# The half blocks of Wo: loaded at head 0 and split ahead of head 4 in the attention stage of a decoder kernel

## The chip, the cores and the metric

The kernel runs on one core of one Trainium2 chip. The metric is the device time of the whole program in microseconds. Three runs of the kernel before took 2469.93 to 2472.96 us, with a median of 2471.3 us.

## The reference, cut to what matters

Three sublayers follow each other, each with a residual and a layer norm: a gated network whose smaller half of gate values is zeroed, cross attention against a context, and a linear layer with 4 bit weights. There are 16 batches of 112 tokens of width 1024. The context has 375 rows for each batch. The change lies in the second sublayer:

```
q = (query @ Wq)  -> 32 heads of 32;  k, v = (context @ Wk, Wv) -> 8 heads of 32, each used by 4 query heads
probs = softmax(q k^T / sqrt(32));  out = probs @ v
x = layernorm(x + out @ Wo)          # Wo: 1024 x 1024, float32
```

## The kernel before, in words

Five passes run one after the other: `make_identities`, `context_pass` (keys and values), `gated_query_pass` (the gated network and the queries), `attend_pass` (scores, exponentials, probabilities times values), and `finish_pass` (the product with Wo, the second norm, the last linear layer and the third norm). Precise float32 products are made of two parts: a rounded copy `hi`, and a low part `lo` that is the original minus `hi`. TensorE then multiplies each of them.

The change is in `attend_pass` (L1298 to L1673). It walks over 16 batches n, and in each over 8 key heads. A head here is a key head with its four query heads, 448 columns in all. Its context is cut into three pieces of 125 rows, so a batch has 24 steps x = 3 h + t. The text counts heads from 0 to 7, so the fifth head is head 4 and the seventh is head 6. The global number of a head is g = 8 n + h.

Each engine has its own written-out order, and semaphores tie them together:

- TensorE (L1605 to L1673): step x makes the scores of head h, piece t (L1632), into one of two PSUM tiles. It then multiplies the probabilities of the head three places earlier (LAG = 3) with the values (L1651). The first three of the six products of a head use `e_hi`, the last three use `e_lo`, and so the wait for `e_lo` of head g - 3 comes at the second step of head g. Head 3 is the one head in `FULL`: it is multiplied in full float32 (L1645) and has no `hi` and no `lo`. After most steps comes a pair of products for the row maxima of the next batch (L1617, 16 pairs in a batch, two PSUM tiles in turn).
- ScalarE (L1482 to L1536): one exponential for each step (L1497), the `hi` copies of heads 1, 2 and 4 (L1504), the copy of each head's result out of PSUM (L1511), the negated maxima (L1487), and the rounded copy of a half block of Wo, `split_w` (L1513 to L1515). An exponential of head g waits until the low part of head g - 4 is made, as that frees its buffer.
- VectorE (L1538 to L1603): the maxima of the next batch (L1545, 16 in a batch) and the `hi` parts of heads 0, 5, 6 and 7 (L1559). In batches 4, 8 and 12 a reciprocal (L1565) comes in addition, at step 22.
- GpSimd, or POOL (L1457 to L1480): the low parts `e_lo` of all heads but head 3 (L1477), through three buffers, and the low part of the half blocks of Wo (L1464).
- SyncE issues every DMA from one queue (L1393 to L1455). In each batch it fetches queries and keys of the following two batches in four parts, puts the maxima, fetches the values of the next batch at head 7, stores results at heads 1, 3, 5 and 7, and loads the half blocks of Wo (`load_w`, L1420).

Wo is brought in as 16 half blocks of 128x512, through two raw buffers `wo_raw`. `w_parts(n)` (L1331) says which batch handles which: batch 0 takes two, batches 1 to 14 one each, batch 15 none. Two constants place this work:

```python
    W_LOAD_AT, W_SPLIT_AT = 3, 6                 # L1319
                    if h == W_LOAD_AT:           # L1440, SyncE: load_w(k)
                if g % KV == W_SPLIT_AT:         # L1469, POOL: split_w(k) ahead of the low part of this head
                    if x == KT * W_SPLIT_AT + 2: # L1528, ScalarE: split_w(k) at the third step of this head
```

POOL's `split_w` waits for ScalarE's copy of the same half block, and ScalarE's waits for the load. A load into a raw buffer waits for POOL's split of the half block two places earlier.

Of the kernel before, what the change touches and what calls it, by code (L numbers as in the profile page):

```python
# [1297 lines left out]
def attend_pass(nc, cy, kd, vd, qd, w_o, wo_hi, wo_lo, ident_f, od, rd):  # L1298
# [17 lines left out]
    HI_DVE = tuple(h for h in range(KV) if h not in HI_ACT + FULL)  # L1316
    LO_POOL = tuple(h for h in range(KV) if h not in FULL)
    NE, NHI, NLO, NO = 4, 3, 3, cy.NO
    W_LOAD_AT, W_SPLIT_AT = 3, 6  # L1319
    V_AT = 7  # L1320
    FIRST = 10
    LO_LAST = (2, 5, 7)
# [585 lines left out]
def build(nc, a, out):  # L1908
    kd = nc.dram_tensor("k_scratch", (B, NQK, 2, HD, 2, CP), F32, kind="Internal").ap()
    vd = nc.dram_tensor("v_scratch", (B, KN, KT * KV * VW), F32, kind="Internal").ap()  # L1910
    qd = nc.dram_tensor("q_scratch", (G, GB, NQK, 2, HD, REP, 2, S), F32, kind="Internal").ap()
    yd = nc.dram_tensor("y_scratch", (G, KD, P, T), F32, kind="Internal").ap()
    y1d = nc.dram_tensor("y1_scratch", (B, S, D), F32, kind="Internal").ap()
    w3d = nc.dram_tensor("w3_scratch", (P, KD, D), BF16, kind="Internal").ap()
    od = nc.dram_tensor("o_scratch", (B, KV, 2, HD, REP, S), F32, kind="Internal").ap()
    rd = nc.dram_tensor("r_scratch", (KV, REP, NT), F32, kind="Internal").ap()
    with ExitStack() as ctx:
        m = Bufs(nc, ctx, "id", Carry.IDENT)
        ident_f = m.sb("ident_f", [P, P], F32)
        ident_b = m.sb("ident_b", [P, P], BF16)  # L1920
        cy = Carry(nc, ctx)
        q_v = qd.rearrange("g b f s d j m q -> (g b) f (s d) (j m q)")
        k_v = kd.rearrange("b m s d v c -> b m (s d) (v c)")
        make_identities(nc, ident_f, ident_b)
        context_pass(nc, cy, a["ctx_t"], a["w_kv"], a["q_weight"], a["q_scale"], a["q_zero"], ident_f, ident_b, kd, vd, w3d,
                     a["x_t"], a["w_gu"])
        gated_query_pass(nc, cy, a["x_t"], a["w_gu"], a["w_d"], a["w_d_tail"], a["x_tok"], a["w_q"], ident_f, ident_b, yd,
                         y1d, qd, q_v, k_v, vd)
        m = Bufs(nc, ctx, "wo", Carry.WO)
        wo_hi = m.sb("wo_hi", [P, KV, D], F32R)  # L1930
        wo_lo = m.sb("wo_lo", [P, KV, D], F32R)
        attend_pass(nc, cy, k_v, vd, q_v, a["w_o"], wo_hi, wo_lo, ident_f, od, rd)
        finish_pass(nc, cy, od, rd, y1d.rearrange("b s d -> (b s) d"), w3d, wo_hi, wo_lo, ident_f,
                    out.rearrange("b s d -> (b s) d"))
# [46 lines left out]
```

## Time and profile before

| | us |
|---|---|
| median of three runs | 2471.3 |
| the profiled execution, its own time | 2470.96 |
| its span from the first to the last instruction | 2468.8 |
| the stage `attend_pass` in the trace | about 1851 to 2235 |

The busy shares of the whole span are TensorE 97%, VectorE 51%, ScalarE 42% and POOL 57%. They are averages over passes with different limits. In a row of a timeline the first number is the start in us from the span's start, the second the length in us, then come the engine, the line, the operation, output<-input by the program's names, and in brackets the idle time of the engine ahead of it with what ended it. A row with x2 or more merges neighbours of one kind. PE is TensorE's multiplying, PEld its weight loads, SPq the DMA queue of SyncE, and DVE and ACT are VectorE and ScalarE.

### The profile page before, as it was taken

The page shows a single profiled execution, that of the slowest core. Times are in us where ns is not written, and L with a number is a line of the kernel's source. Part 1 is how long each engine was busy: PE and PEld are TensorE (multiplying, and loading weights), DVE is VectorE, ACT ScalarE, POOL GpSimd, SP SyncE. Part 2 cuts the span into 40 slices and gives each one's busy share as a digit, 9 for nine tenths or more (in the row PEclk, how much of TensorE's full clock was granted, in tenths as well). Part 3 has the DMA queues.
Part 4 walks back from the last instruction along what each step waited for, and adds up shares of the span by engine and source line. Part 5 has one row for each costly group of instructions (what it writes and reads, how often), then busy time and mean ns, then how long its engine had stood idle before and what let it go on. Part 6 is the DMA issues. An engine that isn't in the chain of part 4 may idle for free. (4 is left out here: it accounts for less than half of the span.)

```text
span 2468.8 us, 33266 instructions
## 1 busy us (share of the span) xinstructions
PE 2405.6 (97%) x12861; PEld 2100.1 (85%) x12874; DVE 1267.3 (51%) x1779; ACT 1046.6 (42%) x1539; POOL 1405.3 (57%) x634
## 2 busy tenths in 40 slices
PE   9999999999999999999999999999999999988998
PEld 8999999988999989999889998899986666656775
DVE  3872302872006950039620169335538888875665
ACT  2111244633336333346333373323328888882111
POOL 5343254875546855448654468445438999992221
PEclk9999999999999999999999999999999999999999
DMA  6565543334332333323343333379986777667673
GB/s 201 176 193 167 188 136 103 95 125 129 117 101 97 119 115 119 114 94 111 117 129 117 103 103 110 101 212 285 291 226 177 187 195 204 180 171 179 175 174 90
DMA packets 255983, 371.76 MB, mean 151 GB/s; under 512 B 127152, under 2 KB 179376, under 8 KB 255568
## 3 DMA queue, kind: packets, MB, share of 16 engines
q1 hardware_dynamic: 255824, 369.61, 50.7%
q8 instruction: 103, 1.69, 0.3%
q14 instruction: 56, 0.46, 0.1%
HBM read 290.15 MB, written 78.70 MB: 149 GB/s over the span
## 5 line engine op out<-in xcount | busy, mean ns | idle before, releaser
L1001 POOL TENSOR_TENSOR gp_w_lo<-cy_raw,gp_w_hi 128x1024 fp32r<-128x1024 f32 (+2 forms) x299 | 721.3, 2413 | 605.2 <-ACT gp_w_hi L876 604.7
L189 PE MATMUL gp_acc<-gp_x_hi,gp_w_hi 128*128 128x448 f32 x1504 | 558.6, 371 | 2.6 <-ACT gp_row L927 2.5
L190 PE MATMUL gp_acc<-gp_x_lo,gp_w_hi 128*128 128x448 f32 x1504 | 550.3, 366 | 0.0
L191 PE MATMUL gp_acc<-gp_x_hi,gp_w_lo 128*128 128x448 f32 x1504 | 550.1, 366 | 0.0
L876 ACT CAST gp_w_hi<-cy_raw 128x1024 fp32r<-128x1024 f32 (+2 forms) x300 | 307.1, 1026 | 309.0 <-PE gp_acc L191 303.5
L1477 POOL TENSOR_TENSOR ap_e_lo<-ap_e,ap_e_hi 125x1344 fp32r<-125x1344 f32 x109 | 332.5, 3080 | 28.7 <-ACT ap_e_hi L1504 16.2
L189 PEld LDWEIGHTS gp_acc<-gp_x_hi,gp_w_hi 128*128 128x128 f32 x1504 | 283.1, 188 | 25.9 <-ACT gp_row L927 4.0
L191 PEld LDWEIGHTS gp_acc<-gp_x_hi,gp_w_lo 128*128 128x128 f32 x1504 | 283.0, 188 | 22.1
L190 PEld LDWEIGHTS gp_acc<-gp_x_lo,gp_w_hi 128*128 128x128 f32 x1504 | 283.3, 188 | 20.8
L487 DVE TENSOR_REDUCE gp_sel_unit<-gp_keys 112x4 f32<-112x2048 f32 x4 | 9.1, 2286 | 544.4 <-ACT gp_keys L888 544.4
L189 PE MATMUL gp_acc<-gp_h_hi,gp_w_hi 128*128 128x448 f32 (+1 forms) x704 | 265.8, 377 | 8.4 <-DVE gp_h_lo L1064 5.6
L191 PE MATMUL gp_acc<-gp_h_hi,gp_w_lo 128*128 128x448 f32 (+1 forms) x704 | 257.3, 365 | 0.0
L190 PE MATMUL gp_acc<-gp_h_lo,gp_w_hi 128*128 128x448 f32 (+1 forms) x704 | 256.9, 365 | 0.0
L1545 DVE TENSOR_REDUCE cy_n_max<-ap_p_s 112x2 f32<-112x750 f32 x240 | 220.1, 936 | 27.8 <-PE ap_p_s L1617 25.7
L1497 ACT ACTIVATE ap_e<-ap_p_t 125x448 f32<-125x448 f32 x384 | 205.1, 545 | 67.5 <-PE ap_p_t L1632 62.2
L336 POOL TENSOR_TENSOR cp_c_lo<-cp_c_raw,cp_c_hi 128x1504 fp32r<-128x1504 f32 x32 | 110.8, 3485 | 144.9 <-ACT cp_c_hi L305 144.9
L480 DVE TENSOR_SCALAR_CACHE_REDUCE gp_keep<-gp_keys,gp_sel_bound 112x2752 bf16<-112x2752 f32 (+1 forms) x56 | 158.2, 2867 | 63.9 <-ACT gp_keys L888 61.6
L894 ACT ACTIVATE gp_act<-gp_acc 128x448 f32<-128x448 f32 x84 | 45.7, 544 | 273.5 <-PE gp_acc L191 273.5
L1632 PE MATMUL ap_p_t<-cy_qs,cy_ks 98*125 98x448 f32 x384 | 155.8, 407 | 1.1 <-ACT ap_e L1497 0.6
L189 PEld LDWEIGHTS gp_acc<-gp_h_hi,gp_w_hi 128*128 128x128 f32 (+1 forms) x704 | 132.2, 188 | 22.8 <-DVE gp_h_lo L1064 6.8
L191 PEld LDWEIGHTS gp_acc<-gp_h_hi,gp_w_lo 128*128 128x128 f32 (+1 forms) x704 | 132.1, 188 | 11.0
L190 PEld LDWEIGHTS gp_acc<-gp_h_lo,gp_w_hi 128*128 128x128 f32 (+1 forms) x704 | 132.5, 188 | 9.2
(207 smaller groups left out, 4318.1 us busy)
## 6 DMA issues: line engine op xcount, KB each, us to landing
cy_raw<-in_w_gu SPq DMA_DIRECT2D x172, 512.0 KB, 3.3
cy_raw<-in_w_d SPq DMA_DIRECT2D x80, 512.0 KB, 3.6
cp_c_raw<-in_ctx_t SPq DMA_DIRECT2D x32, 750.0 KB, 6.6
cy_raw<-in_w_q SPq DMA_DIRECT2D x32, 512.0 KB, 4.3
q_scratch<-gp_q_out SPq DMA_DIRECT2D x64, 224.0 KB, 6.1
cy_qs<-q_scratch SPq DMA_DIRECT2D x64, 224.0 KB, 3.4
k_scratch<-cp_k_out SPq DMA_DIRECT2D x32, 376.0 KB
cy_ks<-k_scratch SPq DMA_DIRECT2D x64, 188.0 KB, 3.7
```

The lines of the kernel that those rows point to most:

```text
L189: nc.tensor.matmul(out, wh, xh, start=first, stop=False)
L190: nc.tensor.matmul(out, wh, xl, start=False, stop=False)
L191: return nc.tensor.matmul(out, wl, xh, start=False, stop=last)
L336: nc.gpsimd.tensor_tensor(c_lo[p][:, ks(h), :], c_raw[p][:, ks(h), :], c_hi[p][:, ks(h), :].bitcast(F32), ALU.subtract).then_inc(lo_done, 1)
L480: self.nc.vector.tensor_scalar(self.keep[:, b, 0:width], self.keys[:, b, 0:width], bound[:, b:b + 1], None, op, ALU.add, accum_out=self.co ...
L876: last = nc.scalar.copy(o, i)
L894: nc.scalar.activation(act_t[:, c, :], a[:, 0:T], ACT.Silu).then_inc(evac, 1)
L1001: last = nc.gpsimd.tensor_tensor(o, i, hi.bitcast(F32), ALU.subtract)
L1477: nc.gpsimd.tensor_tensor(e_lo[g % NLO][:], e[g % NE][:], e_hi[g % NHI][:].bitcast(F32), ALU.subtract).then_inc(lo_pool, 1)
L1497: nc.scalar.activation(e[g % NE][:, x % KT, :], p_t[x % 2][0:KN, 0:T], ACT.Exp, scale=SCALE).then_inc(exped, 1)
L1545: nc.vector.reduce_max(n_max[:, h // 2, 2 * a:2 * a + 2, h % 2], p_s[y % 2][:, :, 0:C], AX_X).then_inc(maxed, 1)
L1632: nc.tensor.matmul(p_t[x % 2][0:KN, 0:T], ks[p][0:KR, h // 2, h % 2, t * KN:(t + 1) * KN], qs[p][:, h // 2, :, h % 2, :], start=True, stop ...
```

## The change

Only the two constants change, and with them three places in the order of work.

```diff
-    W_LOAD_AT, W_SPLIT_AT = 3, 6
+    W_LOAD_AT, W_SPLIT_AT = 0, 4
```

SyncE loads the half block at head 0 of a batch, behind the fetch of the last part of the next batch's queries and keys. ScalarE makes the rounded copy at step 14 in place of step 20: behind the third exponential of head 4, ahead of the first of head 5 and of the `hi` copy of head 4. POOL makes the low part of the half block ahead of `e_lo` of head 4 in place of head 6. Nothing is added or removed.

## Rows read from the trace of the kernel before

**Rows 1.** Busy time in stretches, sum of 13 batches, from split to split of Wo
```profile
sum 306.87, PE 294.63 PEld 205.60 DVE 272.14 ACT 254.55 POOL 294.41; mean PE 22.66 PEld 15.82 DVE 20.93 ACT 19.58 POOL 22.65
```

**Rows 2.** Timeline of POOL, one batch in the middle of the stage
```profile
1985.97 6.11 POOL L1477 TENSOR_TENSOR ap_e_lo<-ap_e,ap_e_hi 125x1344 fp32r<-125x1344 f32 x2 [0.81 <-ACT ap_e_hi L1504]
1992.15 1.29 POOL L1464 TENSOR_TENSOR wo_wo_lo<-ap_wo_raw,wo_wo_hi 128x512 fp32r<-128x512 f32 x1
1993.52 15.24 POOL L1477 TENSOR_TENSOR ap_e_lo<-ap_e,ap_e_hi 125x1344 fp32r<-125x1344 f32 x5
```

**Rows 3.** Waits in the attention stage (total us, times, longest)
```profile
POOL ap_e_lo L1477 <- ACT ap_e_hi L1504: 13.1, 15, 1.5
...
PEld ap_p_o L1651 <- DMA cy_vs<-v_scratch: 0.8, 2, 0.5
```

**Rows 4.** Timeline of ScalarE in the same batch, heads 4 and 6
```profile
1983.19 0.54 ACT L1497 ACTIVATE ap_e<-ap_p_t 125x448 f32<-125x448 f32 x1
1984.14 0.54 ACT L1497 ACTIVATE ap_e<-ap_p_t 125x448 f32<-125x448 f32 x1 [0.41 <-PE ap_p_t L1632]
1984.59 1.30 ACT L1504 CAST ap_e_hi<-ap_e 125x1344 fp32r<-125x1344 f32 x1
...
1989.55 0.60 ACT L1515 CAST wo_wo_hi<-ap_wo_raw 128x512 fp32r<-128x512 f32 x1
1990.06 1.14 ACT L1497 ACTIVATE ap_e<-ap_p_t 125x448 f32<-125x448 f32 x2
```

**Rows 5.** Timeline of TensorE from head 4 to head 4 of the next batch
```profile
1982.17 0.42 PE L1651 MATMUL ap_p_o<-ap_e_lo,ap_vs 125*66 125x448 f32 x1
...
1990.66 0.36 PE L1651 MATMUL ap_p_o<-ap_e_lo,ap_vs 125*66 125x448 f32 x1
...
1996.65 0.41 PE L1651 MATMUL ap_p_o<-ap_e_lo,ap_vs 125*66 125x448 f32 x1 [0.77 <-POOL ap_e_lo L1477]
...
1998.84 0.60 PE L1617 MATMUL ap_p_s<-cy_ks,cy_qs 96*112 96x376 f32 x2
...
2001.32 0.59 PE L1651 MATMUL ap_p_o<-ap_e_hi,cy_vs 125*66 125x448 f32 x2
...
2005.77 0.42 PE L1651 MATMUL ap_p_o<-ap_e_lo,cy_vs 125*66 125x448 f32 x1
```

**Rows 6.** Timeline of VectorE, the same batch: hi of head 6, and maxima
```profile
1989.91 1.55 DVE L1559 TENSOR_SCALAR_CACHE_REDUCE ap_e_hi<-ap_e 125x1344 fp32r<-125x1344 f32 x1 [0.39 <-PE ap_p_o L1645]
...
1997.85 3.56 DVE L1545 TENSOR_REDUCE cy_n_max<-ap_p_s 112x2 f32<-112x750 f32 x4
```

**Rows 7.** Timeline of all engines, the batch before it, which has the reciprocal
```profile
1968.68 0.84 DVE L1565 RECIPROCAL cy_den<-cy_den 128x112 f32<-128x112 f32 x1
...
1975.85 0.60 PE L1617 MATMUL ap_p_s<-cy_ks,cy_qs 96*112 96x376 f32 x2 [0.52 <-DVE cy_n_max L1545]
...
1981.92 0.36 PE L1651 MATMUL ap_p_o<-ap_e_hi,ap_vs 125*66 125x448 f32 x1
```

**Rows 8.** Timeline of POOL in batches 0 and 1
```profile
1865.90 6.09 POOL L1477 TENSOR_TENSOR ap_e_lo<-ap_e,ap_e_hi 125x1344 fp32r<-125x1344 f32 x2 [1.17 <-ACT ap_e_hi L1504]
1872.06 2.67 POOL L1464 TENSOR_TENSOR wo_wo_lo<-ap_wo_raw,wo_wo_hi 128x512 fp32r<-128x512 f32 x2
...
1891.54 6.09 POOL L1477 TENSOR_TENSOR ap_e_lo<-ap_e,ap_e_hi 125x1344 fp32r<-125x1344 f32 x2 [1.50 <-ACT ap_e_hi L1504]
```

**Rows 9.** Timeline of TensorE at the start of batch 1
```profile
1877.91 0.42 PE L1651 MATMUL ap_p_o<-ap_e_lo,cy_vs 125*66 125x448 f32 x1 [2.06 <-POOL ap_e_lo L1477]
```

**Rows 10.** Busy time in a stretch behind it (length, engines, PEclk the granted clock)
```profile
1879.00:1882.50 3.50, 3.50 (x12) 2.78 (x11) 2.32 (x3) 2.56 (x4) 3.50 (x2) 0.51 1.01 270
```

**Rows 11.** Timeline of SyncE's queue: a store, and the load of Wo
```profile
1997.56 0.66 SPq L1410 DMA_DIRECT2D o_scratch<-ap_o_ab  x1
...
2002.09 0.58 SPq L1423 DMA_DIRECT2D ap_wo_raw<-in_w_o  x1
```

**Rows 12.** DMA issues of the stage, KB each, median us to landing
```profile
ap_wo_raw<-in_w_o SPq DMA_DIRECT2D x16, 256.0 KB, 4.0
```

## The prediction

> **What bounds the kernel now.** I read first the busy time from split to split of Wo. A batch of the attention stage takes 306.87 / 13 = 23.61 us, and in it POOL is busy 22.65 us, TensorE 22.66, VectorE 20.93 and ScalarE 19.58 [rows 1]. TensorE's number says little, since its matmuls overlap in the record; its weight loads fill only 15.82 us.
>
> POOL's timeline says more. It runs without a pause but for one place: ahead of the low part of head 4 it is idle 0.81 us, waiting for ScalarE's `hi` of head 4. Everything else follows back to back: heads 4 and 5 in 6.11 us, the split of Wo in 1.29 us, then heads 6, 7, 0, 1 and 2 in 15.24 us, so 3.05 us for a head [rows 2]. Head 3 needs no low part. The same wait comes 15 times with 13.1 us in all [rows 3]: 1.17 us in batch 0, 1.50 us in batch 1 [rows 8], and some 0.80 us in each of the 13 others.
>
> Why the pause has its length: TensorE stands until the low part of head 1 is there, and multiplies it from 1982.17 [rows 5]. Only then do the last scores of head 4 follow, their exponential at 1983.19, the next exponential at 1984.14, the `hi` copy at 1984.59 [rows 4], and POOL goes on at 1985.97. In this time, 3.80 us, POOL has just one low part to make (head 2, 3.05 us). The pause is the rest of it.
>
> So the loop has two strands. **POOL's** takes 7 low parts and one split, 23.61 - 0.81 = 22.80 us. **The other** runs from TensorE's product at 1982.17 over ScalarE, TensorE and VectorE to the same product one batch later at 2005.77 [rows 5]. What this strand needs by itself sets how much of the pause can be won.
>
> **The change, part by part.**
>
> POOL's split. It moves into the pause. The low part of head 2 ends at 1985.16 (1985.97 less 0.81), the split follows with 1.29 us and some 0.07 us between instructions, and head 4 starts near 1986.6 in place of 1985.97: 0.6 us later. Head 6 starts 0.76 us earlier, at 1992.76 in place of 1993.52, as the split no longer stands ahead of it. TensorE waits 0.77 us for head 6 at 1996.65 [rows 5], so it goes on 0.76 us earlier there. The later heads 4 and 5 must not stop TensorE: it takes the low part of head h only in the second step of head h + 3. Head 4's is ready at 1989.02 (1985.97 + 3.05) and taken at 1990.66 [rows 5]; 1.6 us of slack cover the 0.6.
>
> ScalarE's copy. It sits now between the exponentials at 1983.19 and 1984.14. ScalarE is idle 0.41 us there, waiting for TensorE's scores. The copy is 0.60 us long, but takes 0.51 us of the queue (1989.55 to 1990.06), and the exponential gives way after some 0.44 us (1984.14 to 1984.59) [rows 4]. So 1983.19 + 0.44 + 0.51 = 1984.14: it just fits. I cost it at nothing. The bounds: a gain is excluded, since the exponential waits for its scores; the loss is at most the whole 0.60 us, should the gap hide nothing. I take zero, the end that the sum of the rows gives. POOL's wait for the copy is over by about 1984.2, ahead of 1985.16, so it costs nothing while head 2's low part covers it. At step 20 the copy is gone; TensorE's dense work bounds that place, so I count no gain there.
>
> SyncE's load. One issue of 0.58 us and 256 KB leave head 3 (2002.09) and go in ahead of the store at 1997.56 [rows 11, 12]. The store and the fetches up to 2002.09 come 0.58 us later; they are for later heads and batches. The load must land before step 14, near 2006.8. Issued near 1997.5, with 4.0 us to landing, it has 5 us to spare. In batch 0 it is issued behind the first fetches, about 5 us earlier than now. Cost: nothing. The values of the next batch are ahead of it in the queue; what they could cost is the slower rival below.
>
> The second strand. From 1982.17 to VectorE's `hi` of head 6 at 1989.91 everything hangs on ScalarE and on TensorE's float32 products of head 3, and none of it moves. From 1989.91 VectorE is without a pause past its four maxima at 1997.85 [rows 6], and TensorE's pair at 1998.84, longer than others with 0.60 us, starts when the first of these is done [rows 5]. So this pair stays where it is, 16.67 us behind 1982.17, even when TensorE gets head 6 earlier. From the pair to the product of head 1 TensorE needs 6.27 us: in the batch before, the pair starts at 1975.85 and the `hi` product just ahead of it at 1981.92, plus 0.20 us between products [rows 7]. The strand needs 16.67 + 6.27 = 22.94 us. That is above POOL's 22.80, and 0.66 us under 23.60. TensorE's waits for the results copied out of PSUM can take up to 0.09 us of that, so I take 0.62 us for an ordinary batch.
>
> The sum, over the 15 batches with a split:
> - Batches 4, 8 and 12 have the reciprocal, 0.84 us, in the same VectorE chain. The pair comes later there, and TensorE stands 0.52 us for it already [rows 7]. By 6.27 us from 1975.85 it is at 1982.12, against 1982.17. Gain 0.05 each, 0.15 us.
> - Batch 14: no maxima of a batch 16 follow, so POOL alone bounds, 0.80 us.
> - Batch 0 takes two half blocks, 2.67 us on POOL [rows 8]. Its pause of 1.17 us goes wholly; the second copy delays `hi` of head 4 by 0.5 us, which the longer split covers. At the start of batch 1 TensorE stands 2.06 us [rows 9], and its granted clock then falls to 0.51 (1.2 GHz) for a stretch [rows 10]. That stall shrinks below 1 us. The stalls of 0.77 us in later batches leave the clock at 2.4 GHz, so I expect no fall, and the 0.69 us go by which batch 1's pause is longer than the usual 0.81. Together 1.86 us.
> - The other ten: 6.2 us.
>
> Together 1.86 + 6.2 + 0.15 + 0.80 = 9.0 us. The profiled execution took 2470.96 us (span 2468.8 and 2.2 us around it), 0.34 us under the median. So 2471.3 - 9.0 = **2462.3 us**.
>
> **The rivals.**
>
> A, POOL alone bounds. VectorE's chain yields, the whole pause goes: 2471.3 - 13.1 = 2458.2 us. For it: POOL has the most busy time after TensorE, and its pauses sum to 13.1 us [rows 3]. Against it: the pair held by VectorE. Here a rule speaks too: the Trainium skill's Perfetto Trace Analysis (Identifying the Most-Contended Engine) has the engine with the highest occupancy optimized first, with TensorE judged by its weight loads instead. By that rule the engine is POOL, and the sum would be this rival's. Rows 1 agree on POOL, with 22.65 us; rows 6 and 7 show a second chain that occupancy doesn't.
>
> B, ScalarE's copy isn't hidden. `hi` of head 4 and all behind it come 0.60 us later, so the second strand needs 23.54 us: 0.06 us of gain in ten batches, 0.55 us of loss in the three with the reciprocal, 1.26 us gained at the start and 0.2 in batch 14. Gain 0.4 us: 2470.9. With half of it hidden the gain is 4.5 us: 2466.8. Against it: the gap of 0.41 us; for it: it fits without any margin.
>
> C, slower: the values come late. TensorE starts on them at 2001.32, and twice it waited for this transfer, 0.5 us at the longest [rows 3, 5], so they land hardly before they are needed. If the load of Wo, now right behind them, is moved beside them, it takes 256 KB at 270 GB/s [rows 10], some 1.0 us, from them. The product at 2001.32 then starts at 2002.32. From there TensorE needs 4.02 us to the product of head 1 (1998.84 + 6.27 less 2001.09, where it would arrive unhindered): 2006.34 against 2005.77, 0.57 us lost in each of 15 batches: 2479.9. It decides from 0.43 us of lateness on. Against it: the values are issued over 4 us ahead of the load.
>
> D, the chains hold more than I see, and only batches 0, 1 and 14 gain: some 2.7 us, 2468.6.
>
> **How the numbers follow.** Forecast 0.55, A 0.13, B in its parts 0.18 (a third of it at half hidden), C 0.06, D 0.08. What can be told from no change is 0.2%, 4.9 us. Faster takes the forecast, A and a little over half of B: 0.80. Within: the rest of B, D: 0.14. Slower: 0.06. The range reaches from just under A to B half hidden and a little beyond: 2457.8 to 2467.8.
>
> **What would show it.** Right: POOL's pause ahead of head 4 gone in all batches but those with the reciprocal, where it or a pause elsewhere stays; a batch of about 23.0 us; TensorE waiting for VectorE's maxima at the pair of step 6 for some 0.8 us; no fall of the clock near 1880; the exponential behind the copy no later than before. Wrong: batches of 22.8 us (A); `hi` of head 4 later against the product of head 1 (B); waits for the values' transfer in many batches (C); batches still at 23.6 us (D).

## The result, and the profile after

Over 7 runs each, the changed kernel took 2463.85 us at the median (2459.2 to 2465.68) and the kernel before 2470.17 us (2468.67 to 2473.52). The ratio is 0.997, with a 95% interval of 0.9958 to 0.9981. A second comparison, with 5 runs of the changed kernel, gave 0.9964 (0.9951 to 0.9978). So the change saves 0.3% to 0.4%, some 5 to 12 us by the two intervals; 9.0 us were forecast. The profiled execution took 2463.85 us, its span is 2461.7 us.

The stage itself is the clearest measure. I take the start of the first full float32 product of head 3 (L1645) in each batch, and the differences from batch to batch:

| us | batch 0 to 1 | ordinary batches | from 4, 8 and 12 | 14 to 15 |
|---|---|---|---|---|
| before | 25.64 | 23.59 to 23.63 | 23.65, 23.59, 23.60 | 22.85 |
| after | 22.89 | 22.85 to 22.90 | 23.53, 23.52, 23.51 | 21.39 |

POOL's timeline of the changed kernel, at the start of the stage, and in batches 3 to 6:

```profile
1850.55 2.60 POOL L1459 MEMSET cy_ks<- 2x3008 f32 x1 [17.66 <-POOLq L661]
...
1869.24 2.65 POOL L1464 TENSOR_TENSOR wo_wo_lo<-ap_wo_raw,wo_wo_hi 128x512 fp32r<-128x512 f32 x2 [1.11 <-ACT wo_wo_hi L1515]
...
1940.33 21.33 POOL L1477 TENSOR_TENSOR ap_e_lo<-ap_e,ap_e_hi 125x1344 fp32r<-125x1344 f32 x7
1961.74 1.29 POOL L1464 TENSOR_TENSOR wo_wo_lo<-ap_wo_raw,wo_wo_hi 128x512 fp32r<-128x512 f32 x1
...
1986.44 21.32 POOL L1477 TENSOR_TENSOR ap_e_lo<-ap_e,ap_e_hi 125x1344 fp32r<-125x1344 f32 x7 [0.35 <-POOL wo_wo_lo L1464]
2007.84 1.29 POOL L1464 TENSOR_TENSOR wo_wo_lo<-ap_wo_raw,wo_wo_hi 128x512 fp32r<-128x512 f32 x1
2009.31 21.34 POOL L1477 TENSOR_TENSOR ap_e_lo<-ap_e,ap_e_hi 125x1344 fp32r<-125x1344 f32 x7 [0.19 <-POOL wo_wo_lo L1464]
```

The row with x2 holds the two splits of batch 0, and a row with x7 the low parts of one round: heads 4, 5, 6, 7, 0, 1 and 2. The pause of 0.81 us [rows 2] is gone. Seven low parts now follow each other without the split between them, and the split fills the place in front of head 4. What is left, 0.19 to 0.35 us, comes behind the split. The row names POOL's own split as releaser, but that had ended; ScalarE's `hi` of head 4 is the one that comes last, as the next rows show.

ScalarE in the same batch (it answers to rows 4), TensorE, and VectorE:

```profile
2006.47 0.54 ACT L1497 ACTIVATE ap_e<-ap_p_t 125x448 f32<-125x448 f32 x1
2006.91 0.61 ACT L1515 CAST wo_wo_hi<-ap_wo_raw 128x512 fp32r<-128x512 f32 x1
2007.44 0.54 ACT L1497 ACTIVATE ap_e<-ap_p_t 125x448 f32<-125x448 f32 x1
2007.88 1.30 ACT L1504 CAST ap_e_hi<-ap_e 125x1344 fp32r<-125x1344 f32 x1
```

```profile
1982.66 0.36 PE L1651 MATMUL ap_p_o<-ap_e_lo,ap_vs 125*66 125x448 f32 x1
...
1999.23 0.61 PE L1617 MATMUL ap_p_s<-cy_ks,cy_qs 96*112 96x376 f32 x2 [0.83 <-DVE cy_n_max L1545]
...
2005.52 0.36 PE L1651 MATMUL ap_p_o<-ap_e_lo,cy_vs 125*66 125x448 f32 x1
```

```profile
1998.24 3.53 DVE L1545 TENSOR_REDUCE cy_n_max<-ap_p_s 112x2 f32<-112x750 f32 x4
```

The copy stands between the two exponentials, and they are 0.97 us apart, as before (0.95, rows 4). `hi` of head 4 starts 2.36 us behind the low product of head 1 (2007.88 - 2005.52); before it was 2.42. It ends at 2009.18 and POOL goes on at 2009.31. TensorE no longer stands 0.77 us for the low part of head 6 [rows 5]. In its place it stands 0.83 us at the pair of step 6, until the first of VectorE's four maxima (1998.24, 3.53 us for the four) is done. From the product of head 1 (1982.66) to that pair it takes 16.57 us, and from the pair to the next product of head 1 it takes 6.29 us; 16.67 and 6.27 were forecast.

Busy time over the 13 batches between the splits of batches 1 and 14 (it answers to rows 1):

```profile
1893.38:2192.11 298.73, 286.71 (x1364) 210.23 (x1364) 271.72 (x328) 256.23 (x481) 294.40 (x105) 1.00 0.71 196
```

POOL's work is the same, 294.4 us. The time around it fell from 306.9 to 298.7 us.

### The profile page after: what moved, and what is told of

Same layout as the page of the kernel before. It is cut to its first block and busy times, and to the rows that moved or that the text cites. A ratio compares the mean times of both kernels' runs of the same rounds, so it can differ in the third digit from the quotient of the medians.

```text
span 2461.7 us, 33279 instructions
## 1 busy us (share of the span) xinstructions
PE 2403.8 (98%) x12874; PEld 2107.2 (86%) x12874; DVE 1266.6 (51%) x1779; ACT 1049.4 (43%) x1539; POOL 1404.7 (57%) x634
```

## The experiments

The table gives the batch lengths, measured as above, on which most verdicts rest. The typical value stands for the ordinary batches. Single longer batches stand in the last column; each of them holds a wait for a transfer, of the values or of the maxima's low part.

| kernel | us, median | ratio to before (95%) | ordinary | from 4, 8, 12 | single longer ones |
|---|---|---|---|---|---|
| changed, again | 2463.35 | 0.9964 (0.9951 to 0.9978) | 22.88 | 23.52, 23.51, 23.51 | 24.15, 23.25 |
| split of POOL back | 2474.22 | 1.0009 (1.0000 to 1.0018) | 23.60 | 23.60, 23.63, 23.61 | none |
| load alone | 2471.2 | 0.9994 (0.9985 to 1.0003) | 23.61 | 23.62, 23.61, 23.62 | 24.12 |
| copy twice | 2471.57 | 0.9993 (0.9984 to 1.0002) | 23.40 | 24.04, 24.03, 24.04 | 24.11 |
| short low part | 2460.36 | 0.9948 (0.9932 to 0.9965) | 22.89 | 23.52, 23.53, 23.53 | 23.18 |
| small maximum | 2457.62 | 0.9938 (0.9922 to 0.9955) | 22.78 | 22.81, 22.81, 22.81 | 22.99 |
| both of these | 2453.21 | 0.9924 (0.9907 to 0.9940) | 22.27 | 22.78, 22.95, 22.77 | 23.16, 22.40, 22.72 |
| load ahead of the values | 2477.19 | 1.0015 (1.0003 to 1.0027) | 23.6 to 26.9 | 23.52, 23.50, 24.13 | in the range |
| reciprocal at step 19 | 2462.61 | 0.9961 (0.9947 to 0.9975) | 22.89 | 22.90, 22.87, 22.87 | 23.04, 23.48, 23.30 |
| and one half block each | 2463.97 | 0.9951 (0.9936 to 0.9966) | 22.88 | 22.87, 22.86, 22.87 | 23.54 |
| values at head 5 | 2461.85 | 0.9953 (0.9940 to 0.9967) | 22.88 | 23.53, 23.51, 23.52 | 23.11, 22.98 |
| all three | 2462.93 | 0.9954 (0.9940 to 0.9967) | 22.88 | 22.91, 22.91, 22.87 | 23.75, 24.06 |

The kernel before has medians of 2472.5 to 2475.3 us on the chips of these runs, so only the ratios compare from row to row. An interval is 4 to 8 us wide, wider than several of the effects; there the batch lengths of the trace decide.

**The changed kernel again.**

> The changed kernel once more, against the kernel before on the same chip, to see how much of the difference of 6.3 us between the medians is the attention stage and how much falls outside it. Theory (the attention stage alone changed, by 9.7 us in the first trace; 3.4 us that the first trace lost ahead of the stage are chance): the stage again 372 to 373.5 us from the clearing of the key rows to the last low part, batches of 22.9 us (23.5 us with the reciprocal), 7 to 10 us faster than before. Rival (the loss ahead of the stage, or the clock's fall at the stage's start, belongs to the change): the stage's start again near 1850.5 us and only 5 to 7 us faster.

Ratio 0.9964: by it 8.9 us saved, 5.4 to 12.1. From the clearing of the key rows (1848.32) to the end of the last low part (2225.90) the stage took 377.6 us. By the same ends the first trace has 375.9, and the kernel before 385.7; the 372 to 373.5 us of the expectation ended at the start of that low part, and on that measure this run has 374.5. It is longer because two batches took 24.15 and 23.25 us, each with a wait for the values. TensorE's row of the longer one:

```profile
2000.18 0.62 PE L1651 MATMUL ap_p_o<-ap_e_hi,cy_vs 125*66 125x448 f32 x2 [0.83 <-DMA cy_vs<-v_scratch]
```

The stage started at 1848.3 us here and at 1850.6 us in the first trace, against 1847.1 us before; over the fourteen traces of this study, whose work ahead of the stage is the same, it starts between 1845.4 and 1851.8 us, and the kernels are mixed in that span. So I take the 3.4 us by which the first trace was late at this point for chance; they hid a third of the gain in that execution.

**Only POOL's split goes back ahead of head 6.**

```diff
-                if g % KV == W_SPLIT_AT:
+                if g % KV == 6:
```

> Only POOL's split of Wo goes back ahead of head 6; ScalarE's copy and the load stay at their new places. Theory (POOL's pause ahead of head 4 is the whole gain): the pause of 0.8 us comes back, batches of 23.6 us, near 2470 us. Rival (the gain comes from ScalarE's copy leaving head 6, or from the load's place): batches of 22.9 us, near 2464 us.

The pause is back, in its full length, and with it batches of 23.60 us. Its POOL timeline, to be laid beside rows 2:

```profile
1986.24 6.10 POOL L1477 TENSOR_TENSOR ap_e_lo<-ap_e,ap_e_hi 125x1344 fp32r<-125x1344 f32 x2 [0.82 <-ACT ap_e_hi L1504]
1992.42 1.28 POOL L1464 TENSOR_TENSOR wo_wo_lo<-ap_wo_raw,wo_wo_hi 128x512 fp32r<-128x512 f32 x1
1993.78 15.26 POOL L1477 TENSOR_TENSOR ap_e_lo<-ap_e,ap_e_hi 125x1344 fp32r<-125x1344 f32 x5
```

This is the whole change but for one line, and nothing of the gain is left (1.0009, 1.0000 to 1.0018). The gain comes with the place of POOL's split, and so with its pause; the new places of the copy and of the load give nothing without it.

**The load alone.**

```diff
-    W_LOAD_AT, W_SPLIT_AT = 0, 4
+    W_LOAD_AT, W_SPLIT_AT = 0, 6
```

> Only the load is moved to head 0; both splits are at head 6 as before. Theory: the load costs and gives nothing, batches of 23.6 us, within 1 us of the kernel before. Rival (the load beside the values' transfer costs): waits of TensorE for the values in many batches, up to 0.6 us longer batches, up to 8 us slower than before.

Within the uncertainty nothing changed (0.9994). One batch took 24.12 us, with a wait of 1.2 us for the values. The load neither gives nor costs anything that the runs can tell. The updates of the values' semaphore in the traces say the same: from the issue to the last update the values took 6.9 us at the median of 15 transfers in the kernel before, 6.8 in the changed kernel and 6.5 here.

**The copy twice.**

```diff
                 act.wait_ge(wo_loaded[k % 2], 16 * (k // 2 + 1))
+                nc.scalar.copy(wo_lo[:, k // 2, cols(k)], wo_raw[k % 2][:])
                 nc.scalar.copy(wo_hi[:, k // 2, cols(k)], wo_raw[k % 2][:]).then_inc(wo_hi_done, 1)
```

> ScalarE copies each half block of Wo twice at step 14 of the changed kernel (the first copy goes to where the low part is written later). Theory (one copy just fits into ScalarE's gap, and the strand over ScalarE, TensorE and VectorE sets the batch): the second copy delays the exponential behind it and the rounded copy of head 4 by 0.51 us, and a batch grows by as much, to 23.4 us, with the reciprocal to 24.0 us; 7 to 8 us slower than the changed kernel, near 2471 us. Rival (POOL's strand of 22.80 us sets the batch, the other has room): batches stay at 22.9 us, near 2464 us.

Batches of 23.40 and 24.04 us: 0.52 us longer, as expected. So the first copy uses the gap up and the second is paid in full. ScalarE's rows:

```profile
2009.36 0.61 ACT L1515 CAST wo_wo_lo<-ap_wo_raw 128x512 fp32r<-128x512 f32 x1
2009.86 0.62 ACT L1516 CAST wo_wo_hi<-ap_wo_raw 128x512 fp32r<-128x512 f32 x1
2010.38 0.55 ACT L1497 ACTIVATE ap_e<-ap_p_t 125x448 f32<-125x448 f32 x1
2010.82 1.31 ACT L1504 CAST ap_e_hi<-ap_e 125x1344 fp32r<-125x1344 f32 x1
```

The kernel is back at the time of before. That is what rival B forecast for one copy that isn't hidden.

**Less work for POOL, for VectorE, and for both.** In the first, two of the three pieces of the low part of head 5 are made; in the second, the third maximum of a batch reads 16 columns; the third has both cuts.

```diff
-                    nc.gpsimd.tensor_tensor(e_lo[g % NLO][:], e[g % NE][:], e_hi[g % NHI][:].bitcast(F32),
+                    t = slice(0, 2 if g % KV == 5 else KT)
+                    nc.gpsimd.tensor_tensor(e_lo[g % NLO][:, t, :], e[g % NE][:, t, :], e_hi[g % NHI][:, t, :].bitcast(F32),
...
-                nc.vector.reduce_max(n_max[:, h // 2, 2 * a:2 * a + 2, h % 2], p_s[y % 2][:, :, 0:C], AX_X).then_inc(maxed, 1)
+                nc.vector.reduce_max(n_max[:, h // 2, 2 * a:2 * a + 2, h % 2], p_s[y % 2][:, :, 0:C if y != 2 else 16],
+                                     AX_X).then_inc(maxed, 1)
```

> On the changed kernel, POOL makes only two of the three pieces of the low part of head 5 (the third keeps older values, so that part of the product is wrong in its low bits). POOL's own strand falls by 1.0 us, from 22.8 to 21.8 us a batch. Theory (the strand over VectorE's chain sets the batch at 22.88 us): batches stay at 22.9 and 23.5 us, POOL gets a pause of about 1 us, and the time stays within 1.5 us of the changed kernel, near 2463 us. Rival A of the prediction (POOL alone bounds): batches of 21.9 us, some 14 us faster, near 2450 us.

> On the changed kernel, the third of the 16 maxima of a batch reads only 16 columns of each row (so that maximum is of a part of the context). VectorE's chain from the high part of head 6 to the pair of step 6 gets 0.8 us shorter. Theory: TensorE's stand of 0.83 us at that pair vanishes, POOL's strand of 22.80 us bounds: ordinary batches 22.8 us, those with the reciprocal near 22.9 in place of 23.5 us; 2 to 3.5 us faster than the changed kernel, near 2461 us. Rival (TensorE's stand there is not what bounds): no batch changes, near 2464 us.

> Both cuts together: two of three pieces of the low part of head 5, and the third maximum over 16 columns. Theory (two strands of nearly the same length, each hiding the other): only now the batch falls, to 22.0 to 22.2 us, 22.1 us being 22.88 less VectorE's 0.8 us; 10 to 13 us faster than the changed kernel, near 2452 us. Rival (a third strand lies just below, TensorE's or ScalarE's own work): batches of 22.6 to 22.8 us, near 2460 us.

With 1.0 us less for POOL, neither the ordinary batches nor those with the reciprocal got shorter: 22.89 and 23.53 us. POOL waits more in their place. POOL's and TensorE's waits in this run (L1560 is `hi` on VectorE, L1546 a maximum):

```profile
POOL ap_e_lo L1478 <- DVE ap_e_hi L1560: 16.4, 29, 5.8
...
PE ap_p_s L1618 <- DVE cy_n_max L1546: 13.8, 18, 1.5
```

So POOL doesn't bound the changed kernel in these batches. The one exception is the step from batch 14 to 15, which fell from 21.39 to 20.94 us; it is taken up in the part on the prediction. The median of 2460.36 us (0.9948) would by itself allow a gain over the changed kernel, but its interval (0.9932 to 0.9965) overlaps with that of the changed kernel (0.9951 to 0.9978), and the batches show none but the 0.45 us of the last. The Trainium skill's Perfetto Trace Analysis (Identifying the Most-Contended Engine) would have pointed at POOL here, busy for 294.4 of 298.7 us between its splits; a microsecond less of its work gave nothing in the ordinary batches.

With one maximum made short, the batches with the reciprocal fell from 23.52 to 22.81 us, and the ordinary ones only by 0.1 us, to POOL's length of 22.80. With both cuts an ordinary batch takes 22.27 us. That is 0.6 us less, where neither cut alone gave more than 0.1: two strands of almost the same length hide each other. The expected 22.0 to 22.2 us was missed by little. In this trace TensorE still stands 0.20 us for VectorE at the pair of step 6; what else bounds at 22.27 wasn't looked for.

**The load ahead of the values.**

```diff
-                    if h == W_LOAD_AT:
-                        for k in w_parts(n):
+                    if (n, h) == (0, W_LOAD_AT):
+                        for k in w_parts(0):
                             load_w(k)
                     if h == V_AT and n + 1 < B:
+                        for k in w_parts(n + 1):
+                            load_w(k)
                         fetch_v(n + 1)
```

> On the changed kernel, the load of the half block for the next batch goes in ahead of the fetch of the values, at head 7 of the batch before, in place of behind the fetch of queries and keys at head 0. This is rival C of the prediction at its full price: 256 KB stand ahead of the values, some 1.0 us. Theory: the values come up to 1 us later, TensorE waits for them in some batches, and the batch grows by 0 to 0.6 us; 0 to 8 us slower than the changed kernel. Rival (the values land well before they are needed in nearly all batches): no change, and no more waits for the values than before.

By the ratios 0.5% slower than the changed kernel, some 12 us, and in single runs 2469.0 to 2485.1 us. That is more than the 8 us allowed for. TensorE's waits for the values, which came to 0.8 us in the kernel before [rows 3]:

```profile
PEld ap_p_o L1653 <- DMA cy_vs<-v_scratch: 10.4, 7, 2.3
PEld ap_p_o L1653 <- DMA ap_vs<-v_scratch: 8.1, 5, 2.6
```

The weight loads stand up to 2.6 us and the multiplying up to 2.2 us, longer than the 1.0 us worked out from bytes and rate. The transfer itself grew by more than that: by the semaphore's updates it took 8.7 us at the median of its 15 issues, against 6.9 before. With the three longest stands the granted clock falls, as it did in batch 1 before the change [rows 9, 10]. Busy time in two stretches (length, engines, granted clock, DMA share, GB/s):

```profile
1933.00:1936.20 3.20, 1.42 (x8) 0.86 (x6) 1.56 (x2) 3.19 (x6) 3.20 (x2) 1.00 1.01 219
1936.20:1939.70 3.50, 3.09 (x9) 2.50 (x10) 0.94 (x1) 0.96 (x2) 3.50 (x2) 0.53 0.82 204
```

So rival C's mechanism is real, and it costs more than the forecast priced it at. In the change it doesn't act, as the load is issued behind the values.

**The reciprocal at step 19; one half block in each batch.** The first kernel has only the first of the two edits.

```diff
-    RECIP_AT = 22
+    RECIP_AT = 19
...
-        return (0, 1) if n == 0 else (n + 1,) if n < B - 1 else ()
+        return (n,)
```

> On the changed kernel, the reciprocal of batches 4, 8 and 12 stands at step 19 (head 6) in place of step 22, in a place where VectorE waits for the negated maxima and for the product of head 3 anyway. Theory: it leaves VectorE's chain to the pair of step 6, and these three batches fall from 23.5 to 22.9 or 23.0 us; 1.5 to 2 us faster than the changed kernel. Rival (it delays the low part of the maxima and with it the high part of head 6): no gain.

> The reciprocal at step 19, and each of the 16 batches takes one half block of Wo, in place of two in batch 0 and none in batch 15. Theory: in batch 0 the second copy no longer delays the rounded copy of head 4, 0.5 us; in batch 15 POOL has pauses of 3 and 5 us, so the sixteenth split costs little. 2 to 2.5 us faster than the changed kernel, near 2461 us. Rival (the split in batch 15 delays the last heads, on the path to the end of the stage): 0 to 1.5 us faster, no more than without it.

At step 19 the reciprocal falls into waits of VectorE:

```profile
1959.95 0.85 DVE L1565 RECIPROCAL cy_den<-cy_den 128x112 f32<-128x112 f32 x1
...
1961.16 1.55 DVE L1559 TENSOR_SCALAR_CACHE_REDUCE ap_e_hi<-ap_e 125x1344 fp32r<-125x1344 f32 x1 [0.24 <-ACT ap_e L1497]
```

All three batches are down to 22.9 us: 1.9 us less in the trace. But three other batches of the same trace are longer by 1.2 us together, each with a wait for the values, and the ratio 0.9961 can't be told from the changed kernel's 0.9964. One half block in each batch gives 0.5 us at the start (from the clearing of the key rows to the first product of head 3 it takes 21.1 us in place of 21.6) and takes 0.35 us in the last step, from batch 14 to 15 (21.74 in place of 21.39 us). That nearly cancels, as the rival had it.

**The values at head 5; all three.**

```diff
-    V_AT = 7
+    V_AT = 5
```

> On the changed kernel, the fetch of the next batch's values goes from head 7 to head 5, ahead of the maxima, into a stretch in which the DMA engines were busy about 0.3 of the time. Theory (TensorE's few waits for the values are what lengthens single batches to 23.2 or 24.2 us in some executions): no waits for the values, all ordinary batches 22.9 us, 1 to 2 us faster than the changed kernel at the median and with less spread. Rival (773 KB ahead of the two small puts of the maxima delay these): waits of the first scores of a batch for the maxima's low part, more than the 1.5 us in all of the kernel before, and batches longer than 22.9 us.

> The reciprocal at step 19, one half block of Wo in each batch, and the values fetched at head 5, together on the changed kernel. Theory: batches of 22.9 us throughout, also those with the reciprocal, 3 to 4 us faster than the changed kernel, near 2460 us where the kernel before takes 2472.5 us, and so the fastest of the kernels that compute the whole. Rival (the values' new place costs as much as the two others give): no faster than the version without it.

No wait for the values is left in either trace. But the waits for the puts of the maxima's low part grow. In the second of the two:

```profile
PEld ap_p_t L1632 <- DMA cy_qs<-cy_nm_lo: 5.5, 7, 1.8
PE ap_p_t L1632 <- DMA cy_qs<-cy_nm_lo: 3.1, 3, 1.5
```

The changed kernel has 1.6 us in 3 waits and 0.7 us in 2 in these rows. Two ordinary batches took 23.75 and 24.06 us in the second trace. One wait was exchanged for another, as the rival had it, and the 3 to 4 us expected of all three together don't show. The ratios 0.9953 and 0.9954 can't be told from the 0.9951 without the new place, nor from the changed kernel's 0.9964. No version that computes the whole is shown to beat the changed kernel by its time; for the reciprocal at step 19 the trace shows 1.9 us in its three batches that the timing is too coarse to confirm.

## Why the prediction was right, and where it missed

The time lies in the range, 1.6 us above the forecast of 2462.3. The mechanism held for the ordinary batches. That the number came so close is in part luck: the kernel before took 2470.17 us at the median of its 7 runs in place of the 2471.3 that the sum starts from, and the terms below miss in both directions. The steps, one by one:

- **POOL's pause is what can be won.** Right: it vanishes with the change and comes back with the split alone.
- **The second strand, 22.94 us, bounds.** Right in kind: TensorE's stand for VectorE at the pair of step 6 is there, 0.83 us where some 0.8 were named, and the cut at POOL gave nothing in these batches. The strand measures 22.88 us over the ordinary batches (16.57 + 6.29 = 22.86 in the batch shown above), where 16.67 + 6.27 = 22.94 was forecast. So this term of the sum, 0.62 us for an ordinary batch, was mis-sized: it is 0.72. It holds for ten batches, 1.0 us in all. The chain up to VectorE is shorter, and the further 0.04 us taken off for the results copied out of PSUM wasn't lost.
- **Batches 4, 8 and 12.** 0.05 us forecast, 0.09 us measured (23.61 to 23.52 on the mean).
- **ScalarE's copy costs nothing.** Right for the batches with one copy; the second copy showed that one is the most that fits.
- **Batch 14: a step that failed.** 0.80 us forecast, 1.46 measured. POOL does bound this step, as forecast: TensorE stands 0.95 to 0.97 us for each of three low parts in both traces, and the shortened low part took off 0.45 us. But it isn't the pause that is won. POOL's rows, before and after:

```profile
2198.40 6.10 POOL L1477 TENSOR_TENSOR ap_e_lo<-ap_e,ap_e_hi 125x1344 fp32r<-125x1344 f32 x2 [0.81 <-ACT ap_e_hi L1504]
2204.58 1.30 POOL L1464 TENSOR_TENSOR wo_wo_lo<-ap_wo_raw,wo_wo_hi 128x512 fp32r<-128x512 f32 x1
2205.95 12.14 POOL L1477 TENSOR_TENSOR ap_e_lo<-ap_e,ap_e_hi 125x1344 fp32r<-125x1344 f32 x4
```

```profile
2192.11 1.30 POOL L1464 TENSOR_TENSOR wo_wo_lo<-ap_wo_raw,wo_wo_hi 128x512 fp32r<-128x512 f32 x1
2193.60 18.20 POOL L1477 TENSOR_TENSOR ap_e_lo<-ap_e,ap_e_hi 125x1344 fp32r<-125x1344 f32 x6 [0.19 <-POOL wo_wo_lo L1464]
```

  The product of head 3 starts at 2199.23 before and at 2194.38 after. Behind it the old order still has the split to do, ahead of head 6. In the new order the split is already done, and batch 15 has none. POOL reaches the end of the low part of head 1 of batch 15 18.86 us behind the product before (2218.09) and 17.42 us after (2211.80). That is 1.44 of the 1.46 us. The low part of head 2 of batch 15, as of heads 5 and 7, is made by VectorE (L1577), not by POOL, so POOL pauses for 3.2 us there in both kernels.
- **Batch 0 and the clock: the term that failed most.** I forecast 1.86 us. The difference from batch 0 to 1 fell by 2.75 us, as the stand of 2.06 us and the clock's fall behind it are gone. But from the clearing of the key rows to the first product of head 3 in batch 0 it took 21.61 us in place of 19.61. So the start gave 0.75 us. The sum has no term for what came in between: a fall of the clock, to 0.56 of full speed on the mean of the stretch, right at the start of the stage, which the trace before didn't have:

```profile
1861.70:1865.10 3.40, 3.40 (x12) 2.77 (x11) 1.62 (x3) 2.52 (x4) 3.40 (x3) 0.56 0.01 3
```

  The kernel with the reciprocal at step 19 has the same batches 0 and 1 as the changed kernel, and its trace has no fall there. POOL's rows at its start:

```profile
1863.50 2.65 POOL L1464 TENSOR_TENSOR wo_wo_lo<-ap_wo_raw,wo_wo_hi 128x512 fp32r<-128x512 f32 x2
1866.23 21.36 POOL L1477 TENSOR_TENSOR ap_e_lo<-ap_e,ap_e_hi 125x1344 fp32r<-125x1344 f32 x7
```

  It takes 20.13 us to the first product of head 3: 1.5 us less than the changed kernel, which is the fall, and 0.52 us more than before, which is the second copy: ScalarE's exponential behind the copies comes 0.52 us later than before, and with one half block each a changed kernel saves 0.5 us here. The forecast counted that copy as covered by POOL's longer split; for this product it isn't. At the product of batch 1 the loss no longer shows: from the clearing to there it takes 45.25 us before, 44.50 in the changed kernel and 43.44 here (20.13 + 23.31). So in this one trace, where the clock stayed up, the start gave 1.81 us of the 1.86 forecast. The pause of 1.17 us in batch 0 is gone there too. The 1.11 us for which POOL waits ahead of the splits in the changed kernel go with the fall and not with the copies: in the trace with one half block each, which has the fall, POOL waits 1.10 us for a single copy.

  The splits' new place doesn't make the fall: the kernel with the load alone has it too, over 6.8 us in place of 3.4. In the three traces of before, of the changed kernel and of the reciprocal at step 19, TensorE's scores up to 10.5 us behind the clearing start within 0.02 us of each other, with the same stand of 1.47 to 1.48 us for VectorE. Two of these three went on without a fall. Whether the load at head 0 has a part in it stays open: all thirteen traces other than that of the kernel before have it, twelve of them with the fall, and the kernel before has a single trace. The fall near 1880 us, which I expected to go, is gone in the changed kernel.
- **The load costs nothing.** Right for the median. Nine of the ten traces with the load at head 0 and the values at head 7 hold one to four waits for the values of up to 1.2 us. The kernel before has two in its one trace (0.8 us in all). Whether the load makes them more frequent stays open: one trace of each kernel is too few. The load alone showed no slower time, and the values' transfers took no longer than before.

Summed over the stage, the trace shows 9.7 us (385.7 to 375.9): 7.2 from the ten ordinary batches, 0.3 from the three, 1.5 from the last and 0.75 at the start. The first three are 1.0, 0.1 and 0.7 us more than forecast and the start 1.1 us less, so a part of the misses cancels. The first comparison of medians shows 6.3 us (7.4 by its ratio), the second 8.9 by its ratio. What lies between isn't taken apart; the traces show single executions to differ by the time ahead of the stage, the clock at its start, and waits for the values.

Rival A fell with the cut at POOL, which gave nothing in the ordinary batches. B is the mechanism of the copy made twice, C that of the load ahead of the values; neither acts in the change. D is out by the batch lengths.

## What to carry to other kernels

When an engine is busy all the time but for one short pause, ask where the other strand of the loop gets its length before counting the pause as won: here two strands of 22.80 and 22.88 us lay under 23.60, and a cut in either alone gave 0.1 us at most in an ordinary batch. Work moved into a wait of one engine (POOL) can need a helper on another (ScalarE's copy), and the helper's gap is to be measured by the start to start spacing in that engine's rows: 0.51 us fitted, twice that cost 0.52 us a batch. In this stage, where the DMA engines are busy at a share of 1.0 around the large transfer, the place of a small one counted more than its bytes: behind the large one 256 KB cost nothing that the runs could tell, ahead of it they cost 0.5%. And the first and the last round of a loop want a sum of their own, as both terms that failed lie there.

## What the runs showed of the hardware that was not expected

The same instructions ahead of the stage took from 1845.4 to 1851.8 us over fourteen traces. The granted clock fell to its lower level of 1.2 GHz some 10 to 11 us into the stage in twelve of them and not in the two others, though TensorE's rows up to there are the same within 0.02 us in the three traces laid side by side. Such a fall cost 1.5 us at the first product of head 3, as much as two batches of the change give, and 1.1 us one batch later. And 256 KB ahead of a transfer of 773 KB made it take 8.7 us at the median in place of 6.9, where the bytes at the measured rate are worth 1.0 us.
